# Second attention layer: when the value, row and stack tiles are cleared

**Profiler page.** One profiled execution on the slowest core, in us unless ns is written; L12 is line 12 of the kernel. 1 busy time (PEld: TensorE's weight loads), 2 busy tenths in 40 slices (PEclk: granted clock), 3 DMA queues, 4 the chain that ended last, 5 costly groups with the idle time before them and its releaser, 6 DMA issues. The chain is left out here.

```text
span 1946.1 us, 41542 instructions
## 1 busy us (share of the span) xinstructions
PE 1680.1 (86%) x15606; PEld 1488.9 (77%) x15606; DVE 1276.4 (66%) x3680; ACT 1083.3 (56%) x2718; POOL 515.8 (27%) x1047
## 2 busy tenths in 40 slices
PE   6667775399999999999999999999946889888976
PEld 5655553289999999999999999999935777777764
DVE  2346776456677667766776677667645687777763
ACT  1037676257666767576656675667622445444443
POOL 0156575112222322222222222223211111111100
PEclk7677787589999999999999999999967999999997
DMA  4026678633303330333033302330004334443340
GB/s 144 2 74 196 186 216 239 190 89 88 82 10 89 88 89 7 85 88 89 5 86 88 89 18 74 88 73 3 2 1 131 106 119 127 143 133 114 122 131 18
DMA packets 100279, 180.92 MB, mean 93 GB/s; under 512 B 16421, under 2 KB 78501, under 8 KB 92165
## 3 DMA queue, kind: packets, MB, share of 16 engines
q1 hardware_dynamic: 97774, 174.72, 32.0%
q10 hardware_dynamic: 2304, 3.54, 0.6%
HBM read 112.55 MB, written 78.25 MB: 98 GB/s over the span
## 5 line engine op out<-in xcount | busy, mean ns | idle before, releaser
L848 POOL TENSOR_TENSOR ya<-ey,e 128x32 f32<-128x32 f32 x768 | 284.6, 382 | 767.5 <-ACT e L890 762.4
L1130 PE MATMUL ps<-ey 128*128 128x144 f32 x3072 | 415.5, 289 | 3.0 <-DVE ey L994 2.8
L1130 PEld LDWEIGHTS ps<-ey 128*128 128x128 f32 x3072 | 388.2, 190 | 13.1 <-DVE ey L994 12.5
L890 ACT ACTIVATE e<-ps 128x288 f32<-128x288 f32 x768 | 296.3, 419 | 147.0 <-PE ps L1130 113.5
L1154 PE MATMUL ps<-gu,e 128*128 128x144 f32 x2560 | 346.6, 289 | 0.4 <-DVE gu L982 0.4
L1154 PEld LDWEIGHTS ps<-gu,e 128*128 128x128 f32 x2560 | 322.7, 190 | 10.0 <-issue 9.1
L903 ACT ACTIVATE ey<-ps 128x288 f32<-128x288 f32 x640 | 247.8, 410 | 99.0 <-PE ps L1154 69.6
L982 DVE SCALAR_TENSOR_TENSOR gu<-ey,e 128x256 f32<-128x256 f32 x640 | 270.7, 423 | 0.0
L994 DVE SCALAR_TENSOR_TENSOR ey<-ey,ya 128x32 f32<-128x32 f32 x640 | 115.6, 190 | 187.6 <-ACT ey L903 170.0
L979 DVE SCALAR_TENSOR_TENSOR gu<-e,ey 128x32 f32<-128x32 f32 x768 | 159.4, 212 | 81.2 <-ACT e L890 77.0
L1439 PE MATMUL ps<-mask,identb 128*128 128x256 bf16 x512 | 144.2, 282 | 42.6 <-DVE nmax L1344 16.4
(11 more groups left out here) (175 smaller groups left out, 3101.2 us busy)
## 6 DMA issues: line engine op xcount, KB each, us to landing
k_scratch<-k SPq DMA_DIRECT2D x16, 1024.0 KB, 5.5
k2n<-k_scratch SPq DMA_DIRECT2D x16, 1024.0 KB, 11.6
qstk<-tok_parts SPq DMA_DIRECT2D x16, 768.0 KB, 5.5
kstk<-tok_parts SPq DMA_DIRECT2D x16, 768.0 KB, 8.3
tok_parts<-partsb SPq DMA_DIRECT2D x32, 384.0 KB, 2.6
tok_parts<-tok_parts SPq DMA_DIRECT2D x32, 256.0 KB, 6.9
tok_parts<-partsb SPq DMA_DIRECT2D x32, 256.0 KB, 2.9
tok_parts<-partsa SPq DMA_DIRECT2D x16, 384.0 KB, 2.6
```

The source lines that it names most:

```text
L848: pool.tensor_tensor(ya[:, a], ey[:, a, :, P:EW], e2[:, a, :, P:EW], ALU.add).then_inc(ya_done, 1)
L890: act.activation(e2[:, a], prod(a)[:, :, 0:EW], ACT.Copy).then_inc(sq_act, 1)
L1130: last = pe.matmul(prod(a)[:, i, 0:EW], ey[:, a, i, 0:P], ey[:, a, i, :], start=True, stop=True)
```

**Starting point.**

| what | before |
|---|---|
| median of 3 runs | 1939.62 us (1939.51 to 1944.44) |
| profiled execution, its own time | 1947.92 us |
| span of the profile | 1946.1 us |
| TensorE busy (matmul) | 1680.1 us, 86% |
| VectorE busy | 1276.4 us, 66% |
| ScalarE busy | 1083.3 us, 56% |
| GpSimd busy | 515.8 us, 27% |
| mean granted TensorE clock | 0.918 of full speed |

**Reference program.**

```python
h = tok(x)
h = h + L0_attn(layernorm(h))          # attention with 128 landmarks, inverse by iteration
h = h + L0_ffn(layernorm(h))           # ternary weights
# L1_attn: 16 heads of 16 features
scores = (einsum('bqhd,bkhd->bhqk', q, k) + causal_mask) * 0.25
h = h + einsum('bhqk,bkhd->bqhd', softmax(scores), v)
h = h + L1_ffn(layernorm(h))
```

**Change tried.** The clearings become a function that VectorE calls in the first step, behind the scaling of the first normalization. The clearing of rows 96 to 127 of `kstk` is left out; that of `kstkb` stays and comes last. GpSimd and TensorE wait for the five counts of `clear` only where they first write `va` or first read the tiles.

```diff
--- before.py
+++ after.py
@@ -1257,11 +1257,11 @@
 
                 @block.gpsimd
                 def _(pool):
-                    pool.wait_ge(clear, 4)
-
                     for b in STEPS:
                         if has(b + 1):
 
+                            if b == -1:
+                                pool.wait_ge(clear, 5)
                             pool.wait_ge(v_done, b + 2)
                             if has(b - 1):
                                 pool.wait_ge(pv_ps, b * G)
@@ -1329,13 +1329,15 @@
 
                 @block.vector
                 def _(dve):
-                    for x in range(2):
-                        dve.memset(va[x][:], 0.0).then_inc(clear, 1)
-                        dve.wait_ge(clear, 2 * x + 1)
-                        dve.memset(va[x][:, :, :, ONE:ONE + 1], 1.0)
-                        dve.memset(stacks[x][1][STACK:P], 1.0)
-                        dve.memset(npad[x][:], 0.0).then_inc(clear, 1)
-                    dve.wait_ge(clear, 4)
+                    def clear_tiles():
+
+                        for x in range(2):
+                            dve.memset(va[x][:], 0.0).then_inc(clear, 1)
+                            dve.wait_ge(clear, 2 * x + 1)
+                            dve.memset(va[x][:, :, :, ONE:ONE + 1], 1.0)
+                            dve.memset(npad[x][:], 0.0).then_inc(clear, 1)
+                        dve.wait_ge(clear, 4)
+                        dve.memset(stacks[1][1][STACK:P], 1.0).then_inc(clear, 1)
 
                     def maxima(c, u):
 
@@ -1393,6 +1395,8 @@
                         maxima(b + 1, 3)
                         split(b + 2, 0, q_done, q_parts)
                         scale("tern", b + 3)
+                        if b == STEPS[0]:
+                            clear_tiles()
                         maxima(b + 1, 4)
                         split(b + 2, 1, k_done, k_parts)
                         maxima_parts(b + 1, 0)
@@ -1423,8 +1427,6 @@
 
                 @block.tensor
                 def _(pe):
-                    pe.wait_ge(clear, 4)
-
                     def features(kind, c):
                         pe.wait_ge(y_done, (turn[kind, c] + 1) * NT)
                         transpose_y(pe, yT_ps)
@@ -1455,6 +1457,8 @@
                     def transposed_logits(b, u):
 
                         if has(b):
+                            if b == 0 and u == 0:
+                                pe.wait_ge(clear, 5)
                             if u % (PR // 2) == 0:
                                 pe.wait_ge(shift_loaded, (2 * b + u // (PR // 2) + 1) * 16)
                             if b > 0 or u > 0:
```

**After the run.** The edit saved 0.61% of the run time.

The changed kernel takes 1928.66 us (median of 6 runs, 1924.64 to 1933.22) against 1939.65 us before (6 runs, 1936.52 to 1944.46). The ratio is 0.9939, with a 95% interval of 0.9916 to 0.9962: 0.6% faster, 11.0 us by the medians. The forecast was 1929.5 us.

The account below looks back on a forecast made before the run. One serial chain, held up by VectorE's clearings at the second attention layer's start, was taken as the bound: 11.44 - 1.34 = 10.1 us gained, 1939.6 - 10.1 = 1929.5 us, range 1926 to 1933 us.

Parts of the forecast that it names:

- The clearings at the top lie on the path in full: Start of the second attention layer: VectorE's clearings delay the first normalization by 11.44 us, other engines idle, all on the path.
- The dropped clearing is worth 4.36 us: Clearing of kstk at the layer's start: dropping its 3.47 us and 0.89 us gap leaves 7.08 of 11.44 us.
- Of the 7.08 us that are left, 5.74 us fit into the wait for the product and 1.34 us stand out: Behind the first scaling: moved clearings fill VectorE's 5.74 us wait and make the addition of line 1415 1.34 us late.
- The places where GpSimd and TensorE now wait for the clearings cost nothing: GpSimd and TensorE no longer wait at the top; their new waits lie far behind the clearings.
- The sum, 10.1 us: Whole kernel: 11.44 us earlier normalization less 1.34 us of overhang gives a net gain of 10.1 us.
- The danger, a lower clock in the long stretch of the layer: 316.45 us of TensorE work: granted clock falling from 0.99 to 0.96 would cost about 10 us, ending at about 1939.5 us.
- Would a shorter idle time have kept TensorE's clock?: First feed-forward product: a higher clock would end it sooner, but clearings still set line 1415, so little more comes.

Follow-up runs that it names:

- a second series: The unedited changed kernel run again (5 runs) beside 18 runs of the kernel before, on one chip: 1926.19 us against 1938.38 us, ratio 0.9933.

**Why the prediction was right.**

The main cause: VectorE cleared its tiles at the top of the last block, for 11.44 us, while all other engines waited for the first normalization. With the normalization put ahead and one clearing dropped, the stage from the last addition of the block before to the addition behind the first feed-forward product went from 21.51 to 11.04 us, and the time from 1939.65 to 1928.66 us.

- **The clearings at the top lie on the path in full.** The prediction took 11.44 us between the first clearing and the normalization as pure delay. The normalization's first copy now starts 1425.34 - 1424.33 = 1.01 us behind the start of the block before's last addition, where it was 1441.66 - 1428.96 = 12.70 us: 11.69 us earlier. Nearly all of the 0.25 us over the forecast is a shorter gap ahead of VectorE's first instruction of the block (0.32 instead of 0.56 us).
- **The dropped clearing is worth 4.36 us, its row of 3.47 us and the gap of 0.89 us ahead.** The kernel with that clearing dropped and nothing moved shortened the stage by 21.51 - 17.04 = 4.47 us; the kernel with everything moved and that clearing kept lengthened it by 15.52 - 11.04 = 4.48 us against the change. The gap does belong to the clearing, and the price was right to about 0.1 us.
- **Of the 7.08 us that are left, 5.74 us fit into the wait for the product and 1.34 us stand out.** From the end of the scaling to the addition it took 1435.37 - 1428.35 = 7.02 us, and the addition came 1.39 us after the product's end. With the last clearing put later in the first step, the addition was released by TensorE, and came 1.29 us earlier, counted from the same start. That is the whole of the overhang (even then the addition came 0.10 us after the product's end), and it was not given back: in the one profile taken the first logits came after 35.72 us, against 37.08 and 37.50 us in two profiles of the changed kernel.
- **The places where GpSimd and TensorE now wait for the clearings cost nothing,** as forecast: the clearings ended at 1435.33 us, GpSimd first wrote a value tile at 1456.40 us, and TensorE's wait lies behind the first logits, which came at 1461.41 us.
- **The sum, 10.1 us.** The stage gained 10.47 us in the trace (10.16 us against a second profile of the kernel before), the medians differ by 11.0 us, and 12.2 us in a second series (1926.19 against 1938.38 us). The intervals of the two gains, 7.4 to 16.3 us and 7.9 to 18.2 us, are far wider than the 0.8 us by which the measured time misses the forecast: that so small a miss came out is luck, and it is the stage that bears the sum out. Everything behind the stage only shifted: from the first logits to the end it took 469.77 and 470.39 us before, and 469.69 and 469.42 us after.
- **The danger, a lower clock in the long stretch of the layer,** did not come: over a stretch of 360 us, moved by the 15 us of the earlier end, the granted clock was 0.99 again, with 318.08 us of TensorE work against 316.45 us.
- **Would a shorter idle time have kept TensorE's clock?** The prediction left it open, as without effect on the addition. It did not: the product took 3.78 us in the first profiles of both kernels, after 17.07 us of idle time before and 5.23 us after the change, at a granted clock of 0.50 in both. Nor does the longer idle time go with the longer product: in the second profile of the kernel before it took 3.48 us, at a granted clock of 0.57, after the same 17.07 us.

The two halves add up: with all clearings moved and none dropped the stage was 21.51 - 15.52 = 5.99 us shorter, with the one dropped and none moved 4.47 us, together 10.46 us, against 10.47 us for both. In the times the halves are less sure, 7.0 us for the move and 3.5 us for the drop (1931.35 and 1934.84 against 1938.38 us), because one execution scatters by about as much: two profiles of the unchanged kernel reached the end of the block before at 1428.96 and 1422.98 us. What makes the stages ahead scatter was not tried. Among 18 runs of the kernel before, the shortest (1928.54 us) had a mean granted clock of 0.933 and the longest (1948.33 us) one of 0.920; which of the two follows from the other is not shown.

**What to carry to other kernels.**

Set-up work at the start of a block is not small because it is a few microseconds: where the first dependent chain starts on the same engine, as here, all of it is on the path, and it belongs into the first wait of that engine. Measure the wait against the work: 5.74 us of waiting held 7 us of clearing but for 1.3 us, and the next wait, of 6 us, held the rest. Where a change is worth half a per cent and runs scatter by as much or more, judge it by the length of its own stage from one event of the trace to another, in two profiles of each kernel, and not by the difference of two spans.

**What the runs showed of the hardware.**

A clearing cost by its elements per partition here, not by its bytes or partitions, as the rows of the changed kernel show for 32 partitions of 4096 bf16 elements and for 128 partitions of 1024 f32 elements (form, count | busy, mean ns | idle time ahead):

```profile
L1340 DVE MEMSET kstkb<- 32x4096 bf16 x1 | 3.5, 3472 | 0.9 <-DVE npad L1338 0.9
...
L1335 DVE MEMSET va<- 128x1024 f32 x2 | 1.8, 912 | 0.3 <-issue 0.3
...
L1338 DVE MEMSET npad<- 128x64 uint32 x2 | 0.2, 112 | 0.0
```

That is 3472 / 4096 = 0.85 ns and 912 / 1024 = 0.89 ns per element. But such a row is not the whole price. The gap ahead of it grows with it, 0.16 us ahead of 1024 elements and 0.9 us ahead of 4096, and leaving one out saved 4.47 us, which is 1.09 ns per element. The Trainium skill, in "VectorE: DVE Perf Modes", section "Zero memsets can be issued as uint32 (trn2)", says that a memset takes one cycle per element whatever the type; at the 0.96 GHz that this page gives, 4096 elements would take 4.27 us, an estimate. The price measured by the stage agrees with that to 0.2 us, the row's 3.47 us does not. The section's uint32 form is seen in the row of `npad`, whose 128 bf16 elements per partition were cleared as 64 of uint32; the clearing to ones kept its 4096 elements.

TensorE's clock fell within a short idle time here. It was granted 0.98 of full speed in the changed kernel shortly before the block, and 0.50, the level of 1.2 GHz, when TensorE came back after 5.23 us of idle time, behind a stretch that was itself sparse (3.46 us of work in 6 us). The stretches view of the changed kernel (us, busy us (count), granted clock, DMA share, GB/s):

```profile
1418.00:1424.00 6.00, 3.46 (x42) 0.98 0.00 0
1428.30:1429.60 1.30, 1.11 (x4) 0.50 0.00 0
1430.20:1434.00 3.80, 3.78 (x8) 0.50 0.00 0
1439.00:1442.00 3.00, 2.11 (x6) 0.50 0.00 0
1442.00:1445.00 3.00, 3.00 (x10) 0.62 0.00 0
1445.00:1449.00 4.00, 3.06 (x15) 1.00 0.00 0
```

The full level came back only within the projections of the queries and keys.
